# Block ends without GpSimd's drain, and attention's first and last sequences in another order

**Profile.** The page is one execution under the profiler, slowest core; times in us unless marked ns, Lnnn a source line. Parts: engine busy times, 40 slices in busy tenths (PEclk is TensorE's granted clock), DMA queues, the critical chain, the costliest instruction groups (busy, mean ns, idle before and its releaser), DMA issues. The chain is left out here.

```text
span 1909.4 us, 36557 instructions
## 1 busy us (share of the span) xinstructions
PE 1677.8 (88%) x12528; PEld 1367.0 (72%) x12528; DVE 1522.3 (80%) x4382; ACT 1072.9 (56%) x1937; POOL 974.5 (51%) x1010
## 2 busy tenths in 40 slices
PE   4458999975999999999999999999999857999990
PEld 2346777854788888888888888888888745778770
DVE  7769997755887898888889889888888627888884
ACT  2236677754556556565565655656555424777770
POOL 4777510015554465556557556555653323766661
PEclk9999999996999999999999999999999967999995
DMA  7665667730000010001001001000100004777658
GB/s 242 200 225 189 237 250 263 256 128 13 11 11 8 8 22 19 12 19 21 13 15 24 16 12 21 18 13 18 21 15 7 13 12 164 250 246 238 234 181 276
DMA packets 90513, 188.16 MB, mean 99 GB/s; under 512 B 14893, under 2 KB 52442, under 8 KB 79322
## 3 DMA queue, kind: packets, MB, share of 16 engines
q1 hardware_dynamic: 43434, 126.93, 19.8%
q0 software_dynamic: 33840, 46.17, 9.1%
q10 hardware_dynamic: 13056, 12.72, 1.9%
HBM read 131.08 MB, written 54.69 MB: 97 GB/s over the span
## 5 line engine op out<-in xcount | busy, mean ns | idle before, releaser
L569 ACT ACTIVATE f_hid<-f_up_ps,f_w 128x512 f32<-128x512 f32 x312 | 214.9, 689 | 140.5 <-PE f_up_ps L433 132.1
L1650 POOL TENSOR_TENSOR at_sc<-at_sc 128x512 f32<-128x512 f32 x128 | 199.7, 1560 | 149.9 <-DVE at_qk L1740 145.3
L1748 DVE TENSOR_TENSOR at_sc<-at_s_ps,mask 128x384 f32<-128x384 f32 x512 | 251.1, 547 | 0.6 <-PE at_s_ps L1376 0.6
L1740 DVE SCALAR_TENSOR_TENSOR at_qk<-at_exps,at_relus 128x512 f32<-128x512 f32 x256 | 178.0, 707 | 80.3 <-ACT at_relus L1552 79.9
L973 DVE TENSOR_TENSOR f_hid_lo<-f_hid,f_hid_hi 128x512 fp32r<-128x512 f32 x312 | 209.5, 688 | 14.2 <-ACT f_hid_hi L576 4.2
L2053 POOL DMA_INDIRECT x<-finished_rows,slot x120 | 197.4, 1645 | 31.2 <-issue 28.3
L689 POOL DMA_INDIRECT expert_rows<-f_rows_out,f_dest x156 | 165.4, 1061 | 80.6 <-DVE f_rows_out L1001 42.1
L1616 ACT ACTIVATE raw<-at_num_ps 128x512 f32<-128x512 f32 x128 | 76.4, 597 | 207.9 <-PE at_num_ps L1413 207.9
L672 POOL DMA_INDIRECT sent_rows<-f_xn,slot x144 | 149.2, 1036 | 63.5 <-issue 41.8
L1373 PE MATMUL at_s_ps<-at_qk 64*128 64x256 f32 x1024 | 171.7, 412 | 5.6 <-issue 3.2
L1551 ACT ACTIVATE at_exps<-at_proj_ps 128x512 f32<-128x512 f32 x253 | 152.3, 602 | 37.5 <-PE at_proj_ps L1351 30.5
(11 more groups left out here) (349 smaller groups left out, 4693.7 us busy)
## 6 DMA issues: line engine op xcount, KB each, us to landing
f_w<-split_weights SPq DMA_DIRECT2D x78, 1028.0 KB, 5.5
f_got<-sent_rows SPq DMA_DIRECT2D x78, 264.0 KB, 5.1
finished_rows<-f_rows_out POOLq DMA_DIRECT2D x39, 256.0 KB, 3.0
split_weights<-f_split SPq DMA_DIRECT2D x8, 1024.0 KB, 4.8
sent_rows<-f_pads ACTq DMA_DIRECT2D x16, 264.0 KB, 7.8
x<-in_L_attn_x SPq DMA_DIRECT2D x16, 256.0 KB, 5.2
raw<-in_L_ffn_we SPq DMA_DIRECT2D x16, 256.0 KB, 6.4
out_x<-x ACTq DMA_DIRECT2D x16, 256.0 KB, 4.4
```

The lines of the kernel that those rows point to most:

```text
L569: A(hid[:, c, :], up_bank(n)[:, :], ACT.Silu, bias=w[:, i % RING_W, 4 * HID + c:4 * HID + c + 1].bitcast(FP32)).then_inc(s_silu, 1)
L1650: g.tensor_tensor(sc[:, n % RING_SC, :, 3, :], sc[:, n % RING_SC, :, 1, :], sc[:, n % RING_SC, :, 2, :], ALU.add).then_inc(s_sum, 1)
L1740: stt(full, exps[:, p % 2, :], 1.0, relus[:, p % 2, :], ALU.min, ALU.add).then_inc(s_phi, 1)
L1748: last = tt(flat(sc[:, (n // 2) % RING_SC, 2 * (n % 2) + half, 0:3, :]), s_ps[2 * (n % 2) + half][:, 0:3 * P], flat(mask[:, :, :]), ALU.mult)
```

**Timings so far.**

| | us |
|---|---|
| median of 3 runs | 1912.02 (1910.62 to 1912.58) |
| the profiled execution | 1911.1 |
| its span, first to last instruction | 1909.4 |
| PE busy | 1677.8 (88%) |
| VectorE busy | 1522.3 (80%) |
| ScalarE busy | 1072.9 (56%) |
| GpSimd busy | 974.5 (51%) |
| first part | 0 to 418 |
| attention | 434.4 to 1566.2 |
| second part | 1572.9 to the end |

**Task.**

```python
x = x + 0.5 * ffn(layernorm(x))         # first part
x = x + attention(layernorm(x))         # 16 heads of 64, linear causal attention, then a dense gelu layer
x = x + 0.5 * ffn(layernorm(x))         # second part

# ffn: a router picks 2 of 8 experts for each token
logits = silu(xt @ rw1 + rb1) @ rw2 + rb2
h  = silu(xt @ we1[e] + be1[e]);  eo = h @ we2[e] + be2[e]
y  = xt + sum over the two chosen e of softmax(logits)[e] * eo
# attention, per head, with phi(v) = elu(v) + 1 and running sums over the tokens before
num = phi(q) . cumsum(phi(k) v),  den = max(phi(q) . cumsum(phi(k)), 1e-6),  out = (num / den) @ Wo
```

**Change tried.** Five edits, none of which changes what is computed.

1. `ffn_phase` and `attention_phase` open their `Block` with `no_gpsimd_drain=True`: at the three block ends POOL signals without a drain instruction. The other engines still drain, and get one more semaphore event each.
2. `gather_first` can issue part of its transfers, `make_head_sel` is a function, and attention's prologue on DVE, POOL and PE is written in another order.
3. In round s = 32 `find_slots` stands at u = 0, ahead of the denominator, and the eight scatters at u = 0.
4. The waits of PE for `low(3)` and `head_sel` move into the loop, to where their results are first used.
5. In the second part `normalise(start)` comes before `early_tiles()`.

```diff
-        block = ctx.enter_context(nc.Block())
+        block = ctx.enter_context(nc.Block(no_gpsimd_drain=True))
...
             norm_stats(start + 1)
+            normalise(start)
             if begin == start:
                 dve.wait_ge(s_so_far, 1)
                 early_tiles()
-            normalise(start)
...
-            for what in first:
+            for n, what in enumerate(first):
                 if what == ("v", 0, 0, 0):
                     pe.wait_ge(s_split_lo, 3)
+                if n >= 6:
+                    pe.wait_ge(s_proj_out, 4 if n == 6 else 6)
+                    scores(n - 6)
                 project(what)
             pe.wait_ge(s_z, 2)
             pe.wait_ge(s_hT_hi, 1)
             transpose_slot()
-            pe.wait_ge(s_proj_out, 6)
-            for cc in range(2):
-                scores(cc)
-            pe.wait_ge(s_split_lo, 4)
-            pe.wait_ge(s_const, k.n_attn_const)
-            pe.wait_ge(s_head_sel, 1)
...
                     if u == 0 and has_rest(s):
+                        if s == 1:
+                            pe.wait_ge(s_head_sel, 1)
...
                     if u == 3 and has_rest(s):
+                        if s == 1:
+                            pe.wait_ge(s_split_lo, 4)
...
+            k.gather_first(1, 0)
             inverse_std("A", 1)
-            k.gather_first(1)
+            k.gather_first(1, 1, 0)
             inverse_std("B", 1)
+            k.gather_first(1, 1, 1)
             inverse_std("A", 2)
-            g.memset(head_sel_f, 0.0).then_inc(s_const, 1)
             inverse_std("B", 2)
-            for part in range(2):
...
             add_back(2, 0)
             add_back(2, 1)
...
                         sum_blocks(UNITS * s + u)
+                    if s == 0 and u == 1:
+                        make_head_sel()
...
-                    if u == 2 and placed_in(s) is not None and s >= NB:
+                    if u == 0 and placed_in(s) is not None and s >= NB:
                         send(placed_in(s), 0)
                         send(placed_in(s), 1)
...
             first_mean("A", 1, x_of(1))
+            phi(0)
+            phi(1)
             normalise("A", 2, y_of(1), x_of(1), s_y)
             dve.wait_ge(s_y, 2)
             first_mean("B", 1, y_of(1))
-            phi(0)
-            phi(1)
+            phi(2)
+            mask_scores(0)
             dve.wait_ge(s_slot, 1)
             normalise("B", 2, lambda q: z[:, q, :], y_of(1), s_z)
-            low(3)
-            phi(2)
             phi(3)
-            hT_low(1)
-            for cc in range(2):
-                mask_scores(cc)
+            mask_scores(1)
             phi(4)
...
+                    if u == 0 and placed is not None and s >= NB:
+                        find_slots(placed)
                     if u == 0 and rest:
                         ts(den[:, :], num_ps[:, 0:BT], EPS_DEN, None, ALU.max).then_inc(s_den, 1)
...
-                    if u == 0 and s >= 1 and has_z(s - 1):
+                    if u == 0 and has_z(s - 1):
                         hT_low(s + 1)
+                    if u == 2 and s == 0:
+                        low(3)
+                    if u == 3 and s == 0:
+                        dve.wait_ge(s_const, k.n_attn_const)
+                        v.tensor_copy(head_sel[:, :, :], head_sel_f.rearrange("p c h d -> p c (h d)")).then_inc(s_head_sel, 1)
...
-                    if u == 1 and placed is not None:
+                    if u == 1 and placed is not None and s < NB:
                         find_slots(placed)
```

39 lines of the change are left out of this document (20 added, 19 removed).

**Predicted.** PE was taken to bound the sequence loop, so only the edges could gain: 6.5 (prologue and first sequence) + 5.6 (attention's tail, net) + 0.25 (second part's start) = 12.35 us, giving 1899.7 us, range 1893 to 1905.5.

**Effect.** New time over old: 0.9922, so faster.

| | before | after |
|---|---|---|
| median of 5 runs | 1912.58 us (1910.62 to 1917.65) | 1898.03 us (1893.39 to 1900.12) |
| ratio | | 0.9922, 95% interval 0.9909 to 0.9936 |
| profiled execution | 1911.1 us | 1899.98 us |
| its span | 1909.4 us | 1898.2 us |

The ratio is a gain of 14.9 us (12.2 to 17.4). The forecast was 1899.7 us, a gain of 12.35. The same kernel timed a second time has a ratio of 0.9938 (0.9921 to 0.9956), a gain of 11.9 us (8.4 to 15.1), so the timed runs size the gain only to some 3 us.

A forecast was written before the change was run, and what follows sets the result against it.

The forecast's parts named there:

- T0: First block end: attention's first add, waiting for the gathers' landing, starts at 428.9 instead of 434.61, gaining 5.7 us.
- the dear end: Prologue, root B's first POOL instruction: between 0.2 and 1.1 us; taken near the upper figure, z at T0 + 7.0.
- The gather-backs' start and statistics A: Prologue, third sequence: gather-backs 11.0 us earlier, DVE's statistics 11.05 earlier, with PE waiting 3.7 us there.
- the 0.68 of the slots: Attention's tail: finding the last tile's slots ahead of the denominator lengthens the chain to the last add, 0.68 us lost.
- If the whole 4.51 adds: First sequence: POOL's memset and selects ahead of root B cut the gain from 11.0 to 6.5 us, or about 8.
- So 8 less 1.7: First sequence: gain of 8 us less 1.7 of PE clock; 6.5 us taken as left at the second sequence.
- a second hole costs the like again: First sequence: a second PE idle stretch lowers PE's granted clock again, costing about 1.7 us.
- The start of the second part: Norm ahead of table work: 0.25 us gained, from 0.82 of ScalarE wait less DVE's wait for the root.
- (A): Prologue: PE's own work sets it, gather-backs land in time; gain there 12 to 13, 1893.5 us; chance 0.16.
- (B): Prologue: gathers land late, selects and DVE delay each other; gain there 2 to 4, 1902.5 to 1904.5 us; chance 0.15.
- (C): Loop: another phase between POOL, DVE and PE makes each later sequence wait; 0.4 us each eats the gain; chance 0.08.
- (D): Block ends: drain time is the gathers' completion and returns at first use; order alone leaves about 6, 1906 us; chance 0.06.

The follow-up runs named there:

- slots back: Changed kernel with the last tile's slots and scatters in their old place; 1897.84 us, one run.
- norm back: Changed kernel with the second part's first norm behind the table work again; 1894.34 us, one run.
- all: Changed kernel with two gather-backs ahead of root B, memset and selects in POOL's idle time before root A, slots in their old place; 1889.28 us, ratio 0.9879.
- the drain alone: Kernel before with only the drain taken from the three block ends; 1901.18 us, ratio 0.9947.
- order alone: Changed kernel with the drains kept at the block ends; 1901.62 us, ratio 0.9944.

**Why the prediction was right, step by step.**

**Confirmed.** The first end: T0 at w + 10.59, from the landing and not from the drain, 5.65 us gained of the 5.7 forecast. The first z, 9.19 of 9.3: two gathers before root A and one between cost nothing, and the dear end taken for the first root instruction (1.07 us beside the weight split, 437.19 to 438.26 in the trace) was right. The gather-backs' start and statistics A, 11.11 and 10.85 of 11.0 and 11.05, with a hole of 4.17 against 3.7. That these agree to 0.2 us is in part luck. y started 4.66 us behind the first projection and not 4.4, and from y to the gather-backs went 3.17 and not 3.5, so two small errors cancel; and in the three other profiles of this prologue statistics A gained 10.45, 11.67 and 12.16. Attention's end, 7.16 - 0.85 = 6.31 us of 6.3, and the 0.68 of the slots, which measured 0.80 (0.72 of slots, 0.24 of the slower cast, less 0.16 that PE gave back between there and the last add). The third drain was worth nothing, as forecast.

**Mis-sized: the first sequence.** The step "If the whole 4.51 adds, the gain there falls from 11.0 to 6.5 ... it is about 8" gave z at 8 us of gain; it was 9.23 in that profile and 8.4 to 10.5 in all four. From statistics A to z it took 12.08 us before and 13.70 after, so 4.25 us of memset and selects cost only 1.6. Two waits went that I had counted as work. Mean A stood 3.64 us behind the statistics before, 1.63 of it waiting for ScalarE's copies, and stands 2.26 behind them now, because the projections are further ahead. And root B, which took 1.21 and 1.07 us beside a pair of feature maps before (478.74 to 481.09), takes 0.19 and 0.71 now, while DVE waits. The words "if the wait ... takes up a part" named this, but the 8 took the part too small, and the 6.5 is also what the whole 4.51 would leave.

**Mis-sized: the clock.** "So 8 less 1.7" put a loss of 1.7 us of PE's clock behind z. In the profile of after it is 9.23 - 7.91 = 1.3, in a second profile 1.6, and in the two others, slots back and norm back, 0. The windows from w + 54 to w + 62 of the four, in this order, show it as PE's granted clock:

```profile
475.41:483.41 8.00, 6.79 (x44) 5.21 (x45) 6.78 (x14) 2.95 (x7) 5.85 (x4) 0.79 0.15 18
```

```profile
470.61:478.61 8.00, 7.60 (x49) 5.59 (x49) 5.96 (x12) 2.95 (x6) 5.04 (x4) 0.79 0.15 18
```

```profile
475.24:483.24 8.00, 6.87 (x55) 5.48 (x55) 7.28 (x15) 4.89 (x10) 6.55 (x5) 1.00 0.14 18
```

```profile
471.56:479.56 8.00, 8.00 (x77) 6.06 (x81) 6.89 (x14) 4.29 (x8) 4.59 (x4) 1.00 0.15 19
```

It does not follow the second hole's length alone (1.79 and 3.36 us where it was paid, 1.12 and 1.95 where not), and what decides stays open. So "a second hole costs the like again" is right in two profiles and wrong in two.

Together these make 7.9 us in the first profile and 8.8 in the mean of four, where I had 6.5. Behind that, the loop to the last add took 1077.07 us against 1076.81 (0.26 more, with the 0.80 of the slots in it), and attention's end and the norm gave 6.31 and 0.47: 6.5 us where I had 5.85. The sum is 14.4, or 15.3 with the mean. The measured 14.9 (12.2 to 17.4) holds both, and the forecast 12.35 too. The mechanism was right, and the terms of the first sequence were too small. By the trace the forecast is 2 us short (12.35 against 14.4). That 1899.7 lies only 1.7 us from the median is partly luck, as two timings of the same kernel put its gain at 14.9 and 11.9 us.

**The start of the second part.** 0.47 instead of 0.25. I had taken only the 0.82 of ScalarE wait, less a full wait for the root; that wait was 0.35 (1564.65 in the trace).

**The rivals.** (A) is out: the holes are there and go with POOL's work. Its price was too low as well: with the holes gone (kernel "all") the prologue's gain is 70.59 - 54.55 = 16.0 us, not 13. (B) is out as a whole; of its parts the late landing is real, 1 to 2 us in some profiles, and DVE operations beside the selects do take longer. The 3.56 us of the selects did not come off the gain, as DVE waited beside them. (C) is out: 987.8 to 989.3 us of PE work in 1000 in all kernels. (D) is out by the drain alone. What I had not seen is that the early scatters would have hidden attention's drain by themselves.

**What to carry to other kernels.**

Ask of each barrier which arrival is late and what stands behind it: a drain of 10.5 us was worth 5.7 because transfers were in flight, and one of 12.5 nothing because another engine was later. If a long fixed cost can be started earlier by emptying its queue earlier, it may vanish without being removed, and doing both then pays once. In a prologue, look for idle time of the engine that feeds the chain: moving two gather-backs and the selects into POOL's idle stretches was worth most of another 8 us, while the same selects in the wrong place made a new wait as soon as the first was gone.

**What the runs showed that I had not expected.**

POOL's drain cost 6.6 us (before) and 7.06 us (order alone) at attention's end, although in the second case POOL's last scatter had ended at 1538.5, 10 us before the drain began; at the first end it took 10.5 with gathers in flight. The length at one place hardly changed from kernel to kernel: 10.52 and 10.53 us at the first end, and 12.49 and 12.48 at the kernel's end, before and in the order alone. So it is not that of the transfers before it, and what sets it stays open.

The first part's last tile moved by up to 5.7 us from run to run of the same code, and the landing of a pair of gather-backs by 1.7 us. Both are larger than several of the terms that were forecast, and only counting from a row at the edge of the changed stretch made these readable.
